# The LSTM inputs of skip lengths 3 and 4, copied by VectorE into contiguous runs for TensorE

**Profiler page.** How to read it: one execution, slowest core, us unless ns; L and a number is a source line. 1 busy time by engine, 2 the same in 40 slices (tenths; PEclk the granted TensorE clock), 3 DMA queues, 4 the chain that set the end, 5 groups by cost and what they waited for, 6 DMA issues and landing times.

```text
span 534.2 us, 6421 instructions; the slowest of 8 cores (526.0 to 534.2 us)
## 1 busy us (share of the span) xinstructions
PE 513.8 (96%) x2316; PEld 422.2 (79%) x2316; DVE 297.8 (56%) x788; ACT 221.5 (41%) x454; POOL 38.6 (7%) x64
## 2 busy tenths in 40 slices
PE   4899999999999999999999999999999999999994
PEld 2588999899899898998989878888744467768994
DVE  4969645444564445654546787666664546133435
ACT  3742222212252121622215136756588351465642
POOL 2200000000110000200003003000010112000001
PEclk9899999999999999999999999999999998888887
DMA  7201211101111011010000000040030000000001
GB/s 237 80 2 41 58 59 40 39 2 39 40 31 49 1 40 40 1 59 21 2 0 1 0 1 1 20 139 1 1 92 6 1 1 2 0 1 0 0 1 39
DMA packets 15278, 15.89 MB, mean 30 GB/s; under 512 B 912, under 2 KB 10768, under 8 KB 15248
## 3 DMA queue, kind: packets, MB, share of 16 engines
q1 hardware_dynamic: 15248, 15.49, 9.7%
HBM read 14.97 MB, written 0.52 MB: 29 GB/s over the span
## 4 chain that ended last, share of the span: by engine, by line
PE 89%; DVE 6%; ACT 2%; POOL 1%; DMA 1%; issue 1%; POOLq 0%; DVEq 0%; SPq 0%
PE banks L1283 16%; PE banks L1282 16%; PE banks L1281 16%; PE banks L1620 7%; PE banks L1384 5%; PE banks L1386 5%; PE banks L1385 5%; PE banks L1492 5%; PE banks L1308 4%; PE banks L1635 2%; DMA Cb<-in_L_gnn_alpha_train 1%; PE banks L1532 1%; ACT wide L727 1%; PE banks L1276 1%; PE banks L1568 1%
## 5 line engine op out<-in xcount | busy, mean ns | idle before, releaser
L1283 PE MATMUL banks<-Eh,Vl 128*128 128x384 f32 x192 | 64.3, 335 | 0.0
L1281 PE MATMUL banks<-Eh,Vh 128*128 128x384 f32 x192 | 64.3, 335 | 0.0
L1282 PE MATMUL banks<-El,Vh 128*128 128x384 f32 x192 | 64.2, 335 | 0.0
L1283 PE MATMUL banks<-Mh,xl 128*128 128x512 f32 x128 | 50.1, 391 | 0.0
L1281 PE MATMUL banks<-Mh,xh 128*128 128x512 f32 x128 | 50.1, 391 | 0.0
L1282 PE MATMUL banks<-Ml,xh 128*128 128x512 f32 x128 | 50.0, 391 | 0.0
L941 DVE TENSOR_TENSOR S<-banks,Cb 128x256 f32<-128x256 f32 x64 | 27.1, 423 | 37.4 <-PE banks L1283 37.4
L466 ACT ACTIVATE S2h<-S 128x512 fp32r<-128x512 f32 (+1 forms) x19 | 10.7, 565 | 80.5 <-DVE xn L943 80.5
L523 ACT ACTIVATE xn<-xn,znm,zrs 128x128 f32<-128x128 f32 x64 | 26.4, 483 | 34.6 <-DVE znm L916 34.6
L1620 PE MATMUL banks<-H,LW 128*128 128x128 f32 (+3 forms) x144 | 38.7, 434 | 0.8 <-DVE H L1251 0.8
L466 ACT ACTIVATE Vh<-banks 128x512 fp32r<-128x512 f32 x32 | 19.2, 599 | 45.5 <-PE banks L1283 45.4
(11 more groups left out here) (233 smaller groups left out, 1043.5 us busy)
## 6 DMA issues: line engine op xcount, KB each, us to landing
xs<-in_x SPq DMA_DIRECT2D x16, 256.0 KB, 2.9
xsT<-in_xT SPq DMA_DIRECT2D x16, 256.0 KB, 3.2
LW<-in_lw SPq DMA_DIRECT2D x4, 512.0 KB, 6.2
adjT<-in_adjT SPq DMA_DIRECT2D x4, 256.0 KB, 6.5
adj_rows<-in_adj SPq DMA_DIRECT2D x4, 256.0 KB, 8.0
adjm<-in_adj SPq DMA_DIRECT2D x1, 1024.0 KB, 6.9
out<-low SPq DMA_DIRECT2D x4, 128.0 KB, 1.9
early<-in_later SPq DMA_DIRECT2D x1, 384.0 KB, 6.8
```

The lines of the kernel that those rows point to most:

```text
L1281: pe.matmul(dst, lh, rh, start=(k == 0), stop=False)
L1282: pe.matmul(dst, lh, rl, start=False, stop=False)
L1283: mm = pe.matmul(dst, ll, rh, start=False, stop=(k == len(pairs) - 1))
```

**Old kernel.**

- timed runs, median: 530.41 us (lowest 529.84)
- profiled execution: span of its slowest core: 534.2 us (cores 526.0 to 534.2)
- TensorE busy: 513.8 us, 96% of the span
- VectorE busy, ScalarE busy: 297.8 us (56%), 221.5 us (41%)
- chain that ended last: TensorE 89%, VectorE 6%, ScalarE 2%
- of it L1620 (inputs), L1635 (states): 7%, 2%
- granted TensorE clock of core 1, 468 to 523.6 us: 0.81 of full speed
- granted TensorE clock of core 5, 475 to 510 us: 1.00

**Task.**

```python
for p in range(1, MAX_SKIP + 1):              # lengths 1, 2, 3, 4
    nw = Tv // p                              # Tv = 512: 512, 256, 170, 128 windows
    wins = h[:, :nw * p, :].reshape(Bv * nw, p, Hd)
    last = _lstm_last(Wih[p - 1], Whh[p - 1], bih[p - 1], bhh[p - 1], wins)
    idx = jnp.arange(nw) * p + (p - 1)
    h = h.at[:, idx, :].set(last.reshape(Bv, nw, Hd))
# one step: g = x_t @ Wih.T + h @ Whh.T + bias; gates i, f, g, o
#           c = sigmoid(f) * c + sigmoid(i) * tanh(g);  h = sigmoid(o) * tanh(c)
```

**Modification.** For the third and fourth skip lengths, VectorE copies the columns of all steps but the first into `runs`, a view of a tile that lay unused, so that the columns of one step lie side by side. The copy of a batch follows right behind the instruction that writes its last new state of the skip length before. Input products of steps 1 and later read `runs` and wait for the copy; those of the first step read `H3` with its stride as before. Only the first-step block's gate 1, which is computed for step 1, is also taken from `runs`.

```diff
+RUN = N // 3
-        sb("unused", [P, SKIPS, 2, GATES * P])
+        spare = sb("spare", [P, SKIPS * 2 * GATES * P])
+        runs = spare[:, 0:OWN * SKIPS * RUN].rearrange("p (u s n) -> p u s n", u=OWN, s=SKIPS)
...
+        def in_runs(p, st):
+
+            return p >= 2 and st > 0
...
+                    def spread(u):
+
+
+                        q = p + 1
+                        dve.wait_ge(lstm["h"][u], done + 1)
+                        dve.tensor_copy(runs[:, u, 1:q + 1, 0:NW[q]],
+                                        H3[:, u, 0:NW[q] * (q + 1)].rearrange("p (n s) -> p s n", s=q + 1)[:, 1:, :])\
+                           .then_inc(lstm["runs"][u], 1)
+
+                    spreads = st == p and p in (1, 2)
...
+                    if spreads:
+                        spread(0)
                     new_state(1)
+                    if spreads:
+                        spread(1)
...
-                    return pe.matmul(gate(u, gt, p), LW[:, p, 0, gt * P:(gt + 1) * P], window(u, p, st),
+                    if in_runs(p, st):
+
+                        pe.wait_ge(lstm["runs"][u], p - 1)
+                    taken = runs[:, u, st, 0:NW[p]] if in_runs(p, st) else window(u, p, st)
+                    return pe.matmul(gate(u, gt, p), LW[:, p, 0, gt * P:(gt + 1) * P], taken,
                                      start=True, stop=(st == 0))
```

More of the change, by code:

```diff
@@ L291, in build @@
         lstm = {n: [sem(f"lstm_{n}{u}") for u in range(2)]
-                for n in ("mm", "act", "ig", "fc", "c", "tc", "h")}
+                for n in ("mm", "act", "ig", "fc", "c", "tc", "h", "runs")}
         def rows4(v):
```

**Predicted.** The prediction took TensorE to be the bound where the change acts: 530.4 us before, less 6.1 us for contiguous input records, plus 0.2 us for the copies, gave 524.5 us, with a range of 522.5 to 527.5 us.

**Effect.** Run time went down by 1.5%.

The changed kernel takes 522.38 us (522.12 to 523.02) against 530.25 us before: the ratio is 0.9851 with a 95% interval of [0.9839, 0.9863], a gain of 7.3 to 8.5 us.

What follows compares the result with a forecast made beforehand.

Steps and rivals of the forecast that it cites:

- the strided reads: LSTM input products, third and fourth lengths: contiguous records cost what state records cost, 6.15 us less over five steps.
- the price of the contiguous records: Sixteen contiguous records at 2.96 us (170 columns) and 2.31 us (128), against 3.80 us strided: 0.84 and 1.49 us less per step.
- The row of that core: Core 5 at full clock: sixteen contiguous records take 1.97 us, fourth length gives 1.8 us a step, short of 10.6 us.
- that TensorE is the bound, with ScalarE in its shadow: LSTM stage: TensorE matmuls follow without a gap except at a length's first step; VectorE and ScalarE work in their shadow.
- Copies and waits: Four VectorE copies, each under 0.69 us, run during strided first-step matmuls; expected cost 0 to 0.5 us at a length's start.
- The feared exposure of a weight load: Forty products' waits each expose a 0.22 us weight load: 8.9 us back, about 533.2 us; held unlikely, slower by over 2%: 0.03.

**Why the prediction was wrong in its size.**

**Main cause of the measured outcome: the strided reads, confirmed.** It was said that columns three and four apart make TensorE's input records dear (an f32 product is two matmul records in the trace), and that contiguous ones would cost what the records of the running state cost. With the copies kept, and the waits for them that the forty products got, and only the reads strided again the kernel took 530.18 us, 0.9999 [0.9989, 1.0009] of before, while the change is at 0.9851. On cores at full clock, sixteen strided records of the fourth length took 3.79 us before and sixteen contiguous ones 2.31 us after. Added up over the five steps that read contiguously, TensorE's rows give 7.22 us, against a measured gain of 7.3 to 8.5 us. With as many neighbouring columns read in place and no copies (other windows, so other results) the kernel took 523.07 us: it is the step between columns that counts, not the new tile.

**The step that failed: the price of the contiguous records.** The gain per step was taken as 0.84 us (third length) and 1.49 us (fourth) from a core whose granted clock was 0.81 in this stage; there sixteen contiguous records take 2.96 and 2.31 us. In the executions of before that the ratios use, every core has 0.992 or more, and at full clock the same contiguous records take 2.48 and 1.97 us, while the strided ones stay at 3.79 us (3.80 us at 0.81). The strided side does not follow the clock and the contiguous side does, so the gain is larger at the higher clock. A sign stood in the page: the profiled span, 534.2 us, was longer than the timed 530.41 us, and core 5 with its full clock ended at 526.0 us. The row of that core was read, but used only to rule out a gain over 2%. Measured per step, the third length gave 1.16 and 1.32 us, where 0.84 was put, and the fourth 1.81, 1.46 and 1.47 us, where 1.49 was put: 7.22 us against 6.15 us.

**A second step failed: that TensorE is the bound, with ScalarE in its shadow, at every step but the first of a length.** At full clock the fourth length's later steps should have gained 3.79 - 1.97 = 1.82 us; they gained 1.46 and 1.47 us. TensorE's inputs of the second batch then wait for ScalarE to empty that batch's gate banks: 0.29 us before the weight loads at 503.55 us and 0.28 us one step later, where before the change none was waited for. This is read from the trace; no run took the wait away. That the two late steps agree with the 1.49 us put for them is luck, two errors that cancel: a gain priced too low by the clock and a new wait. At full clock the prediction's own sum would have been 2 x 1.31 + 3 x 1.82 = 8.08 us; the two late steps fell 0.71 us short of it, 0.57 us of that as this wait. Another 0.15 us is missing in the first block of the third length, where in both kernels the second batch starts 1.77 us after the first, right behind VectorE's new state for it.

**Copies and waits, said to cost 0 to 0.5 us and put at 0.2 us: nothing measurable.** Four copies of 0.38 to 0.62 us run under the strided first-step matmuls. Kept without their use, they and the forty waits left the time at a ratio of 0.9999; taken away, with neighbouring columns read in place, they left it at 523.07 us, no less than the change's 522.38 us. The feared exposure of a weight load at each of forty waits did not come: in the rows, fourteen records of 170 columns behind those waits follow each other in 2.19 us.

**The sum.** The forecast of 524.5 us was 2.1 us too high. 1.07 us of that is the price of the records, less what these waits took back, 0.2 us the copies, and 0.16 us is the baseline, 530.25 us in place of 530.41 us. The other 0.7 us or so is not in the rows, and not in the profiled executions either: at full clock they span 528.0 us with strided and 520.8 us with contiguous reads, 7.2 us apart. The contiguous reads in place, without copies, gained 6.0 to 7.8 us, so it is within what the runs scatter, and it is left open. The range, 5 us wide, was set around the low price, and the measured time fell just under it.

**What to carry to other kernels.**

Before pricing from a row, see whether the core it stands on had the granted clock of the timed executions. Here a profiled span longer than the timed median, 534.2 against 530.41 us, said that it had not, and prices that do and do not follow the clock then change their ratio. A copy to contiguous columns paid here, where TensorE read an f32 operand three or four columns apart in forty products and VectorE had time to copy; at a step of two columns there is little to win (2.44 against 2.30 us for sixteen records of 170 columns). When TensorE is made faster between two waits, look at which engine frees its banks: here ScalarE holds most of the chain in the last two steps, 2.47 us of the 3.94 us that one takes.

**What the runs showed of the hardware.**

- A strided f32 operand of TensorE has a floor that the granted clock did not move: sixteen records take 3.79 us at a granted clock of 1.00 and 3.80 us at 0.81, with 170 columns three apart (510 columns of memory) or 128 columns four apart (512) alike. Sixteen contiguous records of 128 columns went from 1.97 to 2.31 us. The 1.00 is the 2.4 GHz level; 0.81 lies between that and 1.2 GHz. On core 1 it came in the profiled execution of before between 435 and 440 us (0.84 over that stretch), after five microseconds at 1.00 with TensorE busy all the time.
- The floor goes about with the columns spanned: 2.44 us for sixteen records over 340 columns (170 columns two apart), 3.62 us over 510 and 3.61 us over 512, start to start, is 7.1 to 7.2 ns for each column spanned. Contiguous, 170 columns took 2.30 us. These three spans are all that this estimate rests on.
- A step of two columns is nearly free: 2.44 against 2.30 us for sixteen records of 170 columns, and 4.63 against 4.59 us for the fourth length's first block of 28 records, of which sixteen changed; with all 28 four apart that block took 6.41 us. The Trainium skill, "SBUF — State Buffer", section "Door 1: The DMA port swizzle (why `[64,N]` ≈ `[32,N]`)", says that SBUF is read in lines of 16 bytes and that a line needs at least two hits for full bandwidth; by that, f32 columns two apart give two hits a line and columns four apart one, and these runs agree that the first is cheap and the second dear. Its figure of four f32 as the free stride is not what was measured at four apart (sixteen records of 128 columns: 3.79 us, against 1.97 us contiguous), and the measurement decides.
- VectorE's copies took longer a column at the wider step: 340 columns three apart 0.38 to 0.40 us (1.1 to 1.2 ns a column), 384 columns four apart 0.60 to 0.62 us (1.6 ns). No run separates the step from the rest of what differs between them.
